# Four weight-quantisation steps moved into the matrix stage of a vision-tower kernel

**Profile.** One profiled execution on the slowest core, in us unless ns is written; L12 is line 12 of the kernel. 1 busy time (PEld: TensorE's weight loads), 2 busy tenths in 40 slices (PEclk: granted clock), 3 DMA queues, 4 the chain that ended last, 5 costly groups with the idle time before them and its releaser, 6 DMA issues.

```text
span 580.1 us, 10392 instructions; the slowest of 8 cores (570.9 to 580.1 us)
## 1 busy us (share of the span) xinstructions
PE 459.3 (79%) x3054; PEld 381.5 (66%) x3054; DVE 454.1 (78%) x842; ACT 182.8 (32%) x396; POOL 258.9 (45%) x342
## 2 busy tenths in 40 slices
PE   0158757988999999887985898896899257989877
PEld 0146646877888888875874776684677235878645
DVE  4987778989788888887988689899289966377741
ACT  3744220543333333321322443342210107122210
POOL 3754801666644444443884456556636820000000
PEclk9975977997888888875899799999799875899989
DMA  6500001477988787753781478676617000000001
GB/s 158 191 0 1 4 1 36 119 241 227 237 208 186 182 182 182 182 129 110 253 230 61 125 228 242 208 235 212 218 39 206 24 1 1 2 2 1 2 24 50
DMA packets 37685, 71.62 MB, mean 123 GB/s; under 512 B 19968, under 2 KB 21248, under 8 KB 37632
## 3 DMA queue, kind: packets, MB, share of 16 engines
q1 hardware_dynamic: 37632, 70.98, 44.2%
HBM read 65.72 MB, written 1.05 MB: 115 GB/s over the span
## 4 chain that ended last, share of the span: by engine, by line
PE 41%; DVE 21%; DVEq 11%; DMA 9%; issue 9%; ACT 5%; POOL 4%; SPq 0%; ACTq 0%; POOLq 0%
PE ps L1491 22%; DMA quant<-wd 6%; DVEq L773 5%; PE ps L1811 4%; DVE quant L283 3%; DVE quant L287 3%; PE ps L1609 3%; PE ps L1633 3%; DMA quant<-wgu 2%; PE ps L1471 2%; POOL mx_weights L544 2%; PE ps L1620 1%; POOL quant L682 1%; DVE mx_weights L544 1%; DVE quant L1131 1%
## 5 line engine op out<-in xcount | busy, mean ns | idle before, releaser
L682 POOL TENSOR_TENSOR quant<-quant 128x1024 f32<-128x1024 f32 (+1 forms) x67 | 123.8, 1847 | 9.9
L1491 PE MATMUL ps<-yT_t,ring 128*128 128x257 f32 x416 | 107.8, 421 | 2.8 <-DVE hT_t L1031 2.1
L1491 PEld LDWEIGHTS ps<-yT_t,ring 128*128 128x128 f32 x416 | 86.8, 213 | 17.6 <-issue 3.9
L287 DVE TENSOR_REDUCE quant<-quant 128x32 f32<-128x1024 f32 (+1 forms) x67 | 78.6, 1174 | 3.4 <-DMA quant<-wd 1.5
L274 POOL TENSOR_SCALAR quant<-quant 128x32 int32<-128x32 int32 (+1 forms) x67 | 22.3, 333 | 127.2 <-DVE quant L269 126.2
L1491 PE MATMUL ps<-pz,ring 128*128 128x257 f32 (+1 forms) x208 | 55.9, 412 | 12.3 <-DVE pz L1095 6.3
L788 DVE TENSOR_TENSOR mx_weights<-quant,ps 128x1024 bf16<-128x1024 fp8e4 (+2 forms) x59 | 60.1, 1030 | 5.0 <-issue 0.4
L283 DVE TENSOR_SCALAR quant<-quant 128x1024 fp8e4<-128x1024 f32 (+3 forms) x81 | 60.4, 747 | 2.6 <-POOL quant L682 1.4
L1491 PE MATMUL ps<-mx_weights,ring 128*128 128x257 f32 x224 | 56.9, 411 | 1.4 <-DVE mx_weights L994 1.4
L1491 PEld LDWEIGHTS ps<-pz,ring 128*128 128x128 f32 (+1 forms) x208 | 41.1, 204 | 23.7 <-issue 17.4
L1491 PEld LDWEIGHTS ps<-mx_weights,ring 128*128 128x128 f32 x224 | 45.1, 207 | 8.6 <-issue 1.7
(11 more groups left out here) (251 smaller groups left out, 860.2 us busy)
## 6 DMA issues: line engine op xcount, KB each, us to landing
quant<-wgu SPq DMA_DIRECT2D x43, 512.0 KB, 4.9
quant<-wd SPq DMA_DIRECT2D x16, 512.0 KB, 5.1
ring<-v SPq DMA_DIRECT2D x12, 512.0 KB, 6.3
ring<-wv SPq DMA_DIRECT2D x8, 512.0 KB, 11.3
ring<-wq SPq DMA_DIRECT2D x8, 512.0 KB, 5.6
ring<-wk SPq DMA_DIRECT2D x8, 512.0 KB, 5.6
ring<-wo SPq DMA_DIRECT2D x8, 512.0 KB, 5.3
ring<-wl SPq DMA_DIRECT2D x8, 512.0 KB, 6.0
```

The lines of the kernel that those rows point to most:

```text
L287: return v.tensor_reduce(amax, x, AX.X, ALU.max, apply_absolute_value=True)
L682: pool.tensor_tensor(x, x, per_group(inverse), ALU.mult).then_inc(sem["q_scaled"], 1)
L1491: last = pe.matmul(unit_bank(kind, m)[0:rows_, 0:T], lhs(k), rhs(k), start=k == ks[0], stop=k == ks[-1])
```

**Starting point.**

| what | us |
|---|---|
| median of 3 runs | 580.3 (577.34 to 580.79) |
| the profiled execution's own time | 581.68 |
| its span on the slowest core | 580.1 |
| busy: TensorE / VectorE / GpSimd / ScalarE | 459.3 / 454.1 / 258.9 / 182.8 |
| chain of waits: TensorE / VectorE / DMA / GpSimd | 41% / 21% / 9% / 4% |

**Computes.**

```python
h = S4D-kernel(x)                                  # 16 x 128 x 1024
h = concat(cls_tok, h)                             # 129 rows per sequence
h = h + attention(layernorm(h))                    # Wq Wk Wv Wo, 32 heads, causal
h = h + lowrank_ffn(layernorm(h))                  # U1 V1 silu*up U2 V2, 2752 wide
h = h + (layernorm(h) @ weight.T + bias)           # "wl"
h = h + mx_ffn(layernorm(h))                       # the matrix stage

def mx_qdq(x):       # groups of 32 along the row share a power-of-two scale
    amax  = max|x| over the group
    scale = 2 ** (floor(log2(amax)) - 7)
    return round_to_fp(e=4, m=3, x / scale) * scale
mx_linear(x, w) = mx_qdq(x) @ mx_qdq(w).T
mx_ffn(x) = mx_linear(silu(mx_linear(x, w_gate)) * mx_linear(x, w_up), w_down)
```

**Change tried.** The plan of steps changes: the value layer takes 9 steps and not 11, one step is done before the v2 residuals, wl takes 6 and not 9, and the matrix stage's first four blocks take one each. The four turns of those last pieces come after the products of blocks 2 to 5, and eight turns are left for `end`. y is quantised through load buffers 1 and 2 instead of 0 and 1, and the last two pieces (65 and 66, which use those buffers) are loaded only when y is quantised. y's first half is transposed into bank 1, the turns at `end` alternate with bank 5 and not 7.

```diff
+LATE_STEPS = 4
+LATE = (PIECES - 2, PIECES - 1)
+Y_SLOT = (1, 2)
@@ def piece_points():
     for m in range(KD):
-        put(("v", m), 1 + m % 2 if m < KD - 1 else 1)
+        put(("v", m), 2 if m == 3 else 1)
@@
-    put(("v2",), 0)
+    put(("v2",), 1)
     for m in range(KD):
-        put(("wl", m), 1 if m else 2)
-    put(("end",), PIECES + ROUND_LAG)
+        put(("wl", m), 1 if m < 6 else 0)
+    put(("end",), 0)
+    for f in range(7):
+        put(("mx", f), 1 if f < LATE_STEPS else 0)
+    assert n == PIECES + ROUND_LAG
@@
-PVB, QB = 6, 7
+PVB, QB, SQS_BANK = 6, 7, 5
@@ def turn_bank(p):
-    return QB if p in TURNS["end",] and pe_turns_before(p) % 2 else PVB
+    return SQS_BANK if p in TURNS["end",] and pe_turns_before(p) % 2 else PVB
+
+def turns_until(point):
+    order = list(POINTS)
+    return sum(len(TURNS[q]) for q in order[:order.index(point) + 1])
@@ sync
         for i, point in enumerate(POINTS):
+            if point == ("mx", 0):
+                sp.wait_ge(sem["y_quant"], NB)
+                for p in LATE:
+                    piece(p)
             for p in steps_at(*point):
                 if p >= ROUND_LAG:
-                    if p - ROUND_LAG + XS < PIECES:
+                    if p - ROUND_LAG + XS < LATE[0]:
                         piece(p - ROUND_LAG + XS)
@@ gpsimd
+        steps("v2")
         for m in range(KD):
             add_block(2, m)
@@
         centre(3)
-        steps("end")
         for f in range(NF):
...
             pool.tensor_copy(acls[0:n, f:f + 1], a_blk[0:n, f % 8, CLS:CLS + 1]).then_inc(sem["m_cls"], 1)
+            if f < LATE_STEPS:
+                steps("mx", f)
@@ vector
+        steps("v2")
         with_norm("v2", B2, 2)
         with_norm("wl", BL, 3)
-        steps("end")
@@
-        v.tensor_copy(rcol[:], ps[:, SQS, 0:NB * P].rearrange("p (b l) -> p b l", b=NB)[:, :, 0])
+        v.tensor_copy(rcol[:], ps[:, SQS, 0:NB * P].rearrange("p (b l) -> p b l", b=NB)[:, :, 0])\
+            .then_inc(sem["rows_read"], 1)
+        v.wait_ge(sem["q_scaled"], LATE[0])
@@ mx_quant of y
-                    qsc[:, b], xs[:, b], q8[:, b], dq[:, b]) for b in range(NB)),
+                    qsc[:, b], xs[:, Y_SLOT[b]], q8[:, b], dq[:, b]) for b in range(NB)),
@@
         for f in range(NF):
             act_block(f)
+            if f < LATE_STEPS:
+                steps("mx", f)
@@ scalar
-            turned_back(PVB if b else QB, KD, P, yqT[:, :, COLS[b]], sem["yq_copied"])
+            turned_back((1, PVB)[b], KD, P, yqT[:, :, COLS[b]], sem["yq_copied"])
@@ scalar, after the Silu of block f
+            if ("mx", f) in POINTS:
+                turns("mx", f)
@@ tensor, turn(p)
-            if turn_bank(p) == QB:
-                pe.wait_ge(sem["q_done"], PIECES)
+            if turn_bank(p) == SQS_BANK:
+                pe.wait_ge(sem["rows_read"], 1)
@@ tensor, after the turns of "end"
-        pe.wait_ge(sem["q_copied"], pe_turns_before(PIECES))
...
             pe.wait_ge(sem["y_quant"], b + 1)
-            bank = ps[:, PVB if b else QB].bitcast(BF16).rearrange("p (k m) -> p k m", k=KD)
+            if b:
+                pe.wait_ge(sem["q_copied"], turns_until(("end",)))
+            bank = ps[:, (1, PVB)[b]].bitcast(BF16).rearrange("p (k m) -> p k m", k=KD)
@@ tensor, act_back(q)
+            if q == 0:
+                pe.wait_ge(sem["q_copied"], pe_turns_before(PIECES))
```

More of the change, by code:

```diff
@@ L176, in turn_plan @@
         if point == ("end",):
-            waiting += lately + [p for p in range(PIECES) if not by_dma(p) and p + ROUND_LAG >= POINTS[point][0]]
+            waiting, lately = waiting + lately, []
         plan[point] = waiting[:count]
@@ L452, in tower @@
              "z_copied", "q_max", "q_scales", "q_scaled", "q_limited", "q_done", "q_turned", "q_copied", "v_ones",
-             "y_turned", "y_quant", "yq_turned", "yq_copied", "m_cls", "c_turned", "c_read", "c_quant", "c_back",
+             "y_turned", "rows_read", "y_quant", "yq_turned", "yq_copied", "m_cls", "c_turned", "c_read", "c_quant", "c_back",
              "c_copied", "a_turned", "a_read", "a_quant", "aq_turned", "aq_copied")
```

**Estimate beforehand.** Stages were taken as bound differently: value by TensorE, wl by VectorE with a GpSimd tail, matrix by a gapless TensorE. Terms -2.0 + 3.3 - 3.3 - 0.5 - 1.7 + 3.6 gave -0.6 us, so 579.7 us, range 574 to 585.

**After the run.** Change in run time: -0.89%.

| | before | changed |
|---|---|---|
| median us (9 runs each) | 581.0 (577.34 to 582.54) | 577.12 (572.13 to 582.47) |
| ratio of the runs, 95% interval | | 0.9911 (0.9883 to 0.9939) |
| the profiled execution: own time / span | 581.68 / 580.1 | 572.13 / 570.6 |

What follows compares the result with a forecast made beforehand.

Steps and rivals of the forecast that it cites:

- within 1%: Whole kernel: time within 1% of before, chance 0.68; faster by over 1% had 0.17, slower by over 1% 0.15.
- Value layer: Value stage, 95 to 141 us: two steps leave, each taking a TensorE turn and a ScalarE copy off the chain, -2.0 us.
- TensorE sets the order: Value stage, 95 to 141 us: TensorE sets the order, with two stalls behind ScalarE copies; basis of the -2.0 us.
- The step before v2: Between rank network and v2: a VectorE step enters where VectorE's first residual frees banks and starts GpSimd's additions, +3.3 us.
- wl: Square layer, 429 to 467 us: first block loses a VectorE step, -3.3 us; last two blocks' steps give only -0.5 us.
- y: At the end: ten turns become eight, but y's quantised halves come only at 488.0 and 489.1 us, -1.7 us.
- Matrix stage: From 493 us: four turns, 28 transposes, about 3.2 us on a busy TensorE, plus VectorE steps; +3.6 us in all.
- The late loads: Slower case: loads land late, VectorE steps hold banks and quantisation, matrix stage +8 us, v2 load wait 2 us; 586.1 us.

Runs made afterwards that it cites:

- matrix part: Changed kernel with the value layer back at 11 steps, none before v2, 5 in wl, four in the matrix stage: 578.61 us against 581.15, ratio 0.9947.
- value part: Kernel before with value layer cut from 11 steps to 9, one put before v2, one in wl, none in the matrix stage: 585.8 us against 581.15, ratio 1.0056.

**Why the prediction was right in its direction and wrong in its parts.**

The kernel went from 581.0 to 577.1 us (ratio 0.9911, 0.9883 to 0.9939), where 579.7 us in a range of 574 to 585 and "within 1%" had been forecast. The sum was too small by some 3 us, and it came from terms of which several were wrong and cancelled in part.

**Main cause.** The gain comes mainly from the steps that leave the layer wl for the matrix stage. Those that leave the value layer gain in front what they cost behind, and more than pay for themselves only where the clock is reduced. Two kernels show it, each with one half of the change; the halves add up to the whole. Beside their times stand the mean spans of single cores over the executions, sorted by mean granted clock (0.90 and more is full, 0.83 to 0.885 is reduced):

| kernel | median us | full-clock cores | reduced cores |
|---|---|---|---|
| before | 581.15 | 571.7 | 578.2 |
| two steps out of the value layer, one each to v2 and wl | 585.8 | 574.5 | 581.1 |
| four steps from wl to the matrix stage | 578.61 | 568.4 | 575.3 |
| whole change | 577.12 | 568.7 | 573.4 |

With four steps moved from wl to the matrix stage and nothing else, wl lost 6.8 us (48.0 to 41.2) and y 0.8, while the matrix stage grew by 4.1 (4.5 over its blocks 0 to 4, -0.4 over the later ones). That is -3.5 us in sum, against 2.9 to 3.3 us of gain in the table. With two steps taken out of the value layer alone, the first softmax came 4.4 us earlier on full-clock cores (55.3 us after the first layer-norm mean instead of 59.7), of which at least 2.2 us were left at the end of the layer wo. But wl grew by 4.0 us, the stretch before v2 by up to 0.5 and y by 1 to 2.4, and the kernel became slower. Put on top of the matrix part, the value part changed next to nothing on full-clock cores (568.4 to 568.7) and gave 1.9 us on reduced ones (575.3 to 573.4). Either way it is the smaller half. The slowest core, which sets the kernel's time, was a reduced one in all ten averaged executions of the kernel before and in seven of eight of the changed one.

Point by point:

- **Value layer, forecast -2.0 us from two TensorE turns and a ScalarE copy fewer.** Right on reduced cores, wrong on the others. Where the clock was 0.81 from 100 us on, 11 steps and seven turns put the first softmax at 65.5 to 65.7 us and nine steps and five turns at 62.2 to 62.3, with TensorE and the stalls behind ScalarE copies last; 2.3 to 2.8 us were left at the end of wo. On full-clock cores the gain was 4.4 us at the first softmax and at least 2.2 at the end of wo (206.2 us on the better of two comparable cores before, 204.0 after), and the step that failed there is "TensorE sets the order". VectorE was busy some 14 of every 15 us and came to the first softmax straight from its quantisation steps; with all value-layer turns removed and the 11 steps kept, the first softmax still came at 60.6 us or later. The prediction had read the chain of waits of one core, the slowest, which was a reduced one; that the size came out near is in part luck.
- **The step before v2, forecast +3.3 us, measured +0.5** (18.8 to at most 19.3 us). This is the term that was most wrong. The step that failed is that VectorE's first residual would be delayed by the whole step. VectorE had waited 2.52 us for TensorE before its first residual, 6.0 us after the last product of the low-rank network. After the change it starts 7.5 us after that product, three residuals follow in one go (1.48 us), since their banks had been filled meanwhile, and the rest of the stretch goes at the pace of pairs of GpSimd additions, about 1.3 us each. Timeline of VectorE, core 2 before and core 2 after:

```profile
400.23 0.49 DVE L1031 SCALAR_TENSOR_TENSOR hT_t<-ps,bias_t,hT_t 128x257 f32<-128x257 f32 x1 [2.52 <-PE ps L1491]
```

```profile
401.02 1.48 DVE L1052 SCALAR_TENSOR_TENSOR hT_t<-ps,bias_t,hT_t 128x257 f32<-128x257 f32 x3
```

- **wl, forecast -3.3 and -0.5, measured -3.7 us** (48.0 to 44.3). Right in mechanism and size. One step more at wl's first block, in the kernel with the value part alone, cost 4.0 us, so the two steps off the last blocks were worth next to nothing: GpSimd scales piece 64 and adds block 6 before the mean, and VectorE waits 6.45 us for it after the change. What the forecast could not show is that a further step off, at block 5, gives another 3.1 us (41.2 us).
- **y, forecast -1.7 us, measured -0.8** (19.0 to 18.2). The two turns fewer do not count once y's second half is quantised late: its transposes start at 477.68 us, right after the product that ends at about 477.4, and a copy of 1.03 us and the small copy follow in series. The term missed the half that is quantised last.
- **Matrix stage, forecast +3.6 us, measured +4.5 over blocks 0 to 4 and -0.4 later.** The size held, the make-up did not. Of the 3.6 us I had put 3.2 us of transposes on a busy TensorE (28 of them at the 1.02 us of a turn of eight would even be 3.6). The step that failed is that TensorE stays full there: without the four turns and their copies the five blocks took 12.1 us, exactly as with them. The whole price is that of the steps on VectorE: up to 4.1 us from one block's product to the next, against 1.8 us when no step stands between.
- **The late loads, named as the way to the slower side, did nothing.** They were issued at 477.57 us and first used at 484.34, where VectorE had waited for TensorE's first products and not for the load.

**What is not settled.** Why the value part gives 1.9 us more on reduced cores than on full-clock ones, once the matrix part is there, is open. On cores whose clock fell to 0.81 during the attention, first mean to wo mean took 212.4 to 213.8 us before and 208.9 to 209.1 on four such cores of the changed kernel without its matrix turns; but there the clock fell later (0.91 from 155 to 170 us, against 0.81). Whether the change has a part in when a clock falls, or in how many cores run reduced in an execution, was not tried. And between the first softmax and the wo mean the changed kernel loses about 2 us of its lead to one of the two full-clock cores before, and none to the other; that one core was granted 1.00 from 245 to 260 us, the other and the core after 0.84, which fits but is no proof.

**What to carry to other kernels.**

Where work of one engine is spread as filler over stages, price a moved piece in each stage by what ends last at the stage's handover, and test each half of a move alone. Here a step was worth about 1 us or a little more at the end of wo when taken out of the value layer, 0.5 before v2, 3 to 4 at wl's first block and at its block 5, next to nothing in wl's last two blocks, and about 1 on average in the matrix stage (4.1 for four, two of them smaller). So the move that paid was the one from the dearest place to a cheap one, and the move out of the value layer cost time by itself. Read the chain of waits on cores of each granted clock: in one stage of one kernel it named TensorE on the reduced cores and VectorE on the others, and a look at the slowest core alone showed only the first. An engine that is busy 14 of 15 us can be the limit even if that chain does not name it.

**What the runs showed of the hardware.**

- **A reduced clock that comes in pairs of cores.** In the profile before, cores 0, 1, 4, 5, 6 and 7 were granted 0.81 from 160 to 200 us, and cores 2 and 3 were granted 1.00; at 0.81 TensorE is full (15.00 of 15 us) where at 1.00 it is busy 13.72. In the kernel with the value part alone it was cores 0 and 1 from 100 us on and cores 4 and 5 from about 165 us, while 2, 3, 6 and 7 were granted 1.00 from 130 us to 235 us (window view, core 0 and core 3 before; columns: window, length, busy PE, PEld, DVE, ACT, POOL, clock, DMA share, GB/s):

```profile
155.00:170.00 15.00, 15.00 (x84) 13.46 (x83) 12.14 (x23) 5.22 (x15) 8.60 (x10) 0.81 0.91 207
```

```profile
155.00:170.00 15.00, 13.72 (x85) 12.19 (x85) 13.86 (x26) 5.82 (x18) 7.00 (x8) 1.00 0.97 213
```

  The Trainium skill (TensorE: Matmul & The Clock Gate, Part 1) describes a peak-current limit that takes a whole die to 13/16 of the clock when three of its cores run dense matmuls. The level agrees, 0.81. The extent does not: here one pair of a die was reduced and the other was not, and the measurement decides.
- **VectorE's fp32 limiting operation takes longer beside GpSimd's scaling.** The same 128x1024 operation took 0.68 us while GpSimd was idle and 1.01 to 2.12 us in the value layer, where GpSimd's 1.91 us product ran; so a step costs 3.8 us there and about 3.3 to 3.4 when alone. The reduction of the same tile took 1.21 to 1.22 us in both places. The Trainium skill (SBUF — State Buffer, Who interferes with whom) says that VectorE and GpSimd share one pair of ports, which is locked for a whole instruction; by that rule, the trace agrees. These rows, core 2 after, show the range:

```profile
106.03 2.12 DVE L297 TENSOR_SCALAR quant<-quant 128x1024 fp8e4<-128x1024 f32 x1
...
110.89 1.01 DVE L297 TENSOR_SCALAR quant<-quant 128x1024 fp8e4<-128x1024 f32 x1
...
398.73 0.68 DVE L297 TENSOR_SCALAR quant<-quant 128x1024 fp8e4<-128x1024 f32 x1
```
